# Relation rows made inside the edge loop of a graph network, TensorE's round of one block instead of two

**Trace summary.** How to read it: one execution, slowest core, us unless ns; L and a number is a source line. 1 busy time by engine, 2 the same in 40 slices (tenths; PEclk the granted TensorE clock), 3 DMA queues, 4 the chain that set the end, 5 groups by cost and what they waited for, 6 DMA issues and landing times. The chain is left out here.

```text
span 5408.4 us, 151735 instructions
## 1 busy us (share of the span) xinstructions
PE 3848.2 (71%) x53685; PEld 3301.3 (61%) x53685; DVE 4189.4 (77%) x6976; ACT 2044.7 (38%) x3339; POOL 1608.2 (30%) x1667
## 2 busy tenths in 40 slices
PE   4728888789938867888884985666666666666664
PEld 4627777568837756888882325555555555555554
DVE  7779999556688878999996337777777777777775
ACT  0016666422210014666662433333333333333331
POOL 0020000000000000000001007777777777777770
PEclk9999999789969988999996995555555555555556
DMA  1013323235616636777773986555555555555551
GB/s 34 0 46 133 129 126 133 98 133 219 226 64 221 222 115 183 214 214 213 214 213 93 397 341 149 143 144 141 144 142 142 143 141 143 143 141 145 143 141 18
DMA packets 740003, 830.96 MB, mean 154 GB/s; under 512 B 602168, under 2 KB 610085, under 8 KB 714354
## 3 DMA queue, kind: packets, MB, share of 16 engines
q1 hardware_dynamic: 685942, 719.39, 42.7%
q0 software_dynamic: 53984, 110.54, 8.2%
HBM read 636.82 MB, written 192.88 MB: 153 GB/s over the span
## 5 line engine op out<-in xcount | busy, mean ns | idle before, releaser
L2610 POOL DMA_INDIRECT a_srow<-relations,a_idx x1616 | 1550.7, 960 | 493.9 <-issue 492.7
L2755 PE MATMUL psum<-a_planes,a_hot 128*128 128x64 bf16 x12120 | 755.4, 241 | 57.6 <-DVEq L2636 53.2
L2755 PEld LDWEIGHTS psum<-a_planes,a_hot 128*128 128x128 bf16 x12120 | 685.6, 129 | 109.0 <-issue 81.1
L911 PE MATMUL psum<-lin_planes,lin_counts 125*128 125x192 bf16 x7650 | 670.4, 248 | 11.1 <-ACT lin_counts L848 5.6
L911 PEld LDWEIGHTS psum<-lin_planes,lin_counts 125*128 125x128 bf16 x7650 | 640.2, 99 | 23.8 <-issue 13.9
L2787 PE MATMUL psum<-a_weight,a_srow 128*65 128x40 f32 x3232 | 394.0, 309 | 298.9 <-ACT a_weight L2731 298.9
L749 DVE TENSOR_TENSOR lin_room<-lin_hot_iota,lin_cur 125x1024 bf16<-125x1024 bf16 (+1 forms) x742 | 581.8, 855 | 22.7 <-issue 16.2
L2787 PEld LDWEIGHTS psum<-a_weight,a_srow 128*65 128x65 f32 x3232 | 370.6, 229 | 325.2 <-issue 325.2
L2722 ACT CAST a_planes<-psum 128x768 bf16<-128x768 f32 x202 | 161.4, 799 | 1017.2 <-DVEq L2631 1007.3
L848 ACT CAST lin_counts<-psum 128x500 bf16<-128x500 f32 (+1 forms) x689 | 410.3, 710 | 285.4 <-PE psum L893 281.3
L1987 PE MATMUL psum<-e_now,e_lines 125*128 125x64 bf16 x8100 | 476.4, 193 | 42.9 <-DVE e_lines L1869 40.9
(11 more groups left out here) (418 smaller groups left out, 7034.0 us busy)
## 6 DMA issues: line engine op xcount, KB each, us to landing
e_lines<-edge_keys SPq DMA_DIRECT2D x200, 832.0 KB, 5.1
lin_counts<-count_store SPq DMA_DIRECT2D x100, 1600.0 KB, 6.2
relations<-r_rows SPq DMA_DIRECT2D x49, 2048.0 KB, 6.3
count_store<-lin_counts SPq DMA_DIRECT2D x50, 1600.0 KB, 5.2
a_win<-relations SPq DMA_DIRECT2D x808, 96.0 KB
a_keys<-pair_keys SPq DMA_DIRECT2D x202, 256.0 KB, 4.1
a_ef<-in_edge_attr_dram SPq DMA_DIRECT2D x201, 256.0 KB
a_srow<-relations,a_idx POOLq DMA_INDIRECT x1616
```

What stands on the lines that cost most here:

```text
L911: last = self.nc.tensor.matmul(lin.sum_ps[s], lin.counts[0:BLK, s, h, :], lin.planes[0:BLK, h, :], start=(h == 0), stop=(h == plan.nb - 1))
L2610: pool.indirect_dma_start(out=srow[:, b, j, 0:2 * D], out_offset=None, in_=table, in_offset=bass.IndirectOffsetOnAxis(ap=idx[:, b, j:j + 1 ...
L2755: last = nc.tensor.matmul(head_ps[b][:, j * D:(j + 1) * D], hot[:, b, c, j * P:(j + 1) * P], planes[:, b, k, q, c, :], start=(c == 0 and k ...
```

**Starting point.**

- median of 3 runs: 5414.03 us (5412.81 to 5416.46)
- the profiled execution: 5410.17 us, span 5408.4 us
- PE busy, whole span: 3848.2 us (71%)
- DVE busy: 4189.4 us (77%)
- ACT busy: 2044.7 us (38%)
- POOL busy: 1608.2 us (30%)
- edge loop: about 2084 to 2882 us of the span
- relation stage: about 2933 to 3224 us

**Computes.**

```python
def _L2_gnn_ref(x_bk_c, edge_index_batched, W, ...):        # the edge stage
    x_i, x_j = x_bk_c[row], x_bk_c[col]
    h = jnp.einsum('ec,oc->eo', jnp.concatenate((x_i, x_j - x_i), axis=1), W)
    inv = bn_gamma * jax.lax.rsqrt(bn_var + BN_EPS)
    h = h * inv + (bn_beta - bn_mean * inv)
    h = h * jax.nn.sigmoid(h)
    return jax.ops.segment_sum(h, row, num_segments=x_bk_c.shape[0])

def _L3_gnn_ref(nfeat, efeat, src, dst, etype, relation_weight, res_w1, res_w2):
    h_proj = jnp.einsum('nd,rde->rne', nfeat, relation_weight)   # the relation rows, 32 x 6250 x 64
    t_r, h_r = h_proj[etype, src], h_proj[etype, dst]
    att = jnp.sum(t_r * jnp.tanh(h_r + efeat), axis=-1)
    ...                                                      # softmax by node, weighted sum of h[src]
x = _layernorm(x + _L2_gnn_ref(x, ...), axis=-1)
x = _layernorm(x + _L3_gnn_ref(x, ...), axis=-1)
```

**Patch.** The relation stage is gone. Its work moves into the edge loop: when a block's sums are done, VectorE takes mean and variance and a first guess of the root, GpSimd refines the root in three Newton steps, makes the block's final nodes and splits them into bf16 planes, TensorE turns them (two blocks later) and makes the four products of 512 columns (three blocks later), one in each group's step, ScalarE copies them and x into a tile and issues the stores in two halves per block. TensorE's program holds one block per turn of its loop instead of two, with one bank of sums (`sum_ps`) and single buffers for the block's own planes (`now`) and the turned rows (`x_t`); the freed banks hold the turned rows and two product banks. The round that covers unfitting edges (`rest`) runs before the loop and adds to x. The relation weights are split in the ends stage, just ahead of the edge stage; the two tiles are cleared by VectorE at the start of the uncovered stage, and the attention stage loads the nodes.

```diff
@@ ends_stage: the relation weights' bf16 planes @@
+                    if g == len(parts) // 3:
+                        dve.wait_ge(w_first, 1)
+                        v.tensor_tensor(w_left[:, :], w_raw[:, :], first_w, ALU.subtract)
+                        dve.drain().then_inc(w_left_ready, 1)
+                    if g == 3 * len(parts) // 4:
+                        dve.wait_ge(w_second, 1)
+                        v.tensor_tensor(third_w, w_left[:, :], second_w, ALU.subtract)
...
+                        nc.scalar.copy(first_w, w_raw[:, :])
+                        act.drain().then_inc(w_first, 1)
+                        nc.scalar.copy(mixed_w[0:D, :], first_w[0:D, :])
...
@@ EdgeMessages.__init__ @@
-        self.now = sb("now", [P, 2, 2, PLANES * D], bf16)
+        self.now = sb("now", [BLK, 2, PLANES * D], bf16)
...
+        self.y = sb("y", [BLK, 2, 2, D], bf16)
+        self.x_t, self.ident16 = sb("x_t", [P, 2, P], bf16), sb("ident16", [P, P], bf16)
+        self.out = sb("out", [BLK, 2, plan.rel // 2, 2 * D])
...
-        self.sum_ps = [chip.psum[:, (4 + s) * CHUNK:(4 + s) * CHUNK + PLANES * D] for s in range(2)]
+        self.sum_ps = chip.psum[:, 4 * CHUNK:4 * CHUNK + PLANES * D]
+        self.back_ps = chip.psum[:, 5 * CHUNK:5 * CHUNK + P].bitcast(bf16).rearrange("p (k c) -> p k c", k=2)
+        self.product_ps = [chip.psum[0:BLK, (6 + t) * CHUNK:(7 + t) * CHUNK] for t in range(2)]
@@ EdgeMessages @@
+    def tail(self, relate):
+
+        steps = 2 * self.GROUPS
+        loops = self.plan.nb // 2
+        for n in range(steps + 5):
+            relate(loops + n // steps, n % steps)
+
+    def there(self, b):
+
+        return not isinstance(b, int) or 0 <= b < self.plan.nb
+
+    def quarter(self, h, k):
+
+        b, g = 2 * h + k // self.GROUPS, k % self.GROUPS
+        return (b - 3, g - 1) if g else (b - 4, 3)
...
+    def gpsimd(self, pool):
+        nc, plan = self.nc, self.plan
+        g = nc.gpsimd
+
+        def node(h, s):
+            b = 2 * h + s
+            row = self.x[:, bass.ds(b, 1), :].rearrange("p o d -> p (o d)")
+            mean, var, root = self.mean_var[:, s, 0:1], self.var[:, s, :], self.scale[:, s, :]
+            pool.wait_ge(self.stats_ready, b + 1)
+            pool.nop(nofuse=True)
+            for _newton in range(3):
+                g.tensor_tensor(self.step1[:, :], root, root, ALU.mult)
+                pool.drain()
+                g.tensor_tensor(self.step1[:, :], self.step1[:, :], var, ALU.mult)
+                pool.drain()
+                g.tensor_scalar(self.step1[:, :], self.step1[:, :], -0.5, 1.5, ALU.mult, ALU.add)
+                pool.drain()
+                g.tensor_tensor(root, root, self.step1[:, :], ALU.mult)
+                pool.drain()
+            node = self.node[:, s, :]
+            g.tensor_scalar(node, self.whole[:, s, :], mean, root, ALU.subtract, ALU.mult)
+            pool.wait_ge(self.back, b + 1)
+            pool.nop(nofuse=True)
+            pool.drain()
+            y = self.y[:, :, :, :]
+            g.tensor_copy(y[:, 0, 0, :], node)
+            g.tensor_copy(row, node)
+            pool.drain()
+            g.tensor_tensor(self.left[:, :], node, y[:, 0, 0, :], ALU.subtract)
+            pool.drain()
+            g.tensor_copy(y[:, 0, 1, :], self.left[:, :])
+            pool.drain()
+            g.tensor_tensor(y[:, 1, :, :], broadcast(self.left[:, :], 1, 2), broadcast(y[:, 0, 1, :], 1, 2), ALU.subtract)
+            pool.drain().then_inc(self.y_ready, 1)
+
+        with pool.Fori(0, plan.nb // 2) as h:
+            for s in range(2):
+                node(h, s)
@@ EdgeMessages.vector, scalar, tensor @@
         def take(h, s):
+            b = 2 * h + s
+            if not self.there(b):
+                return
             dve.wait_ge(self.scattered, steps * h + (G * s + 2 * G))
             dve.nop(nofuse=True)
+            row = self.x[:, bass.ds(b, 1), :].rearrange("p o d -> p (o d)")
+            v.tensor_reduce(self.block[:, :], self.sum_ps[0:BLK, :].rearrange("p (k d) -> p d k", d=D), AX.X, ALU.add)
+            dve.drain().then_inc(self.added, 1)
+            v.scalar_tensor_tensor(out=self.whole[:, s, :], in0=self.block[:, :], scalar=self.cells.verdict[0:BLK, 0:1], in1=row,
+                                   op0=ALU.mult, op1=ALU.add)
+            dve.drain()
+            v.bn_stats(self.stats[:, :], self.whole[:, s, :])
+            dve.drain()
+            v.bn_aggr(self.mean_var[:, s, :], self.stats[:, :])
+            dve.drain()
+            v.tensor_scalar(self.var[:, s, :], self.mean_var[:, s, 1:2], LN_EPS, None, ALU.add)
+            dve.drain()
+            v.tensor_single_scalar(self.halved[:, :], self.var[:, s, :].bitcast(I32), 1, op=ALU.arith_shift_right)
+            dve.drain()
+            v.tensor_scalar(self.scale[:, s, :].bitcast(I32), self.halved[:, :], -1.0, ROOT_GUESS, ALU.mult, ALU.add)
+            dve.drain().then_inc(self.stats_ready, 1)
+
+        def turned(h, s):
             b = 2 * h + s
-            v.tensor_reduce(self.block[:, :], self.sum_ps[s][0:BLK, :].rearrange("p (k d) -> p d k", d=D), AX.X, ALU.add)
-            dve.drain()
-            v.scalar_tensor_tensor(out=self.sums[:, bass.ds(b, 1), :].rearrange("p o d -> p (o d)"), in0=self.block[:, :],
-                                   scalar=self.cells.verdict[0:BLK, 0:1],
-                                   in1=self.x[:, bass.ds(b, 1), :].rearrange("p o d -> p (o d)"), op0=ALU.mult, op1=ALU.add)\
-                .then_inc(self.added, 1)
+            if not self.there(b):
+                return
+            dve.wait_ge(self.back, b + 2)
+            dve.nop(nofuse=True)
+            if not isinstance(b, int) or b >= 1:
+                dve.wait_ge(self.product, self.quarters * b)
+                dve.nop(nofuse=True)
+            v.tensor_copy(self.x_t[:, :, 0:BLK], self.back_ps[:, :, 0:BLK]).then_inc(self.xt_ready, 1)
+
+        def relate(h, k):
+            if k in (0, 4):
+                turned(h - 2 + k // 4, 1 - k // 4)
+            if k == 2:
+                take(h - 1, 1)
 
         def body(h, k, first, last):
+            if k == 2:
+                take(h - 1, 1)
+            if k == 6:
+                take(h, 0)
             if not (last and k + 2 >= steps):
                 lines(*((h, k + 2) if k + 2 < steps else (h + 1, k + 2 - steps)))
+            if k in (0, 4):
+                turned(h - 2 + k // 4, 1 - k // 4)
             places(h, k)
             left_over(h, k)
             if not (first and k < 1):
                 third_part(*self.before(h, k, 1))
-            if k == 2 and not first:
-                take(h - 1, 1)
-            if k == 6:
-                take(h, 0)
 
         v.tensor_copy(self.digits[:, :], self.wide[:, :])
-        dve.drain()
+        v.tensor_copy(self.ident16[:, :], self.chip.ident[:, :])
+        dve.drain()
+        rest.vector(dve)
         lines(0, 0)
         lines(0, 1)
         dve.sem_inc(self.third_ready, G)
+        dve.sem_inc(self.xt_ready, 1)
         self.stretch(dve, body)
-        h = plan.nb // 2 - 1
-        third_part(h, steps - 1)
-        take(h, 1)
-
-    def scalar(self, act):
+        third_part(plan.nb // 2 - 1, steps - 1)
+        self.tail(relate)
+
+    def scalar(self, act, rest):
         nc, plan, G = self.nc, self.plan, self.GROUPS
         steps = 2 * G
-        def now(h, s, b):
-            nc.scalar.copy(self.now[0:BLK, s, :, :],
+
+        def now(b):
+            nc.scalar.copy(self.now[:, :, :],
                            self.planes[0:BLK, bass.ds(b, 1), :, :, :].rearrange("p o t k d -> p (o t) (k d)")).then_inc(self.now_ready, 1)
 
-        def message(h, k):
+        def message(h, k, last):
             at = steps * h + k
             act.wait_ge(self.pre_ready, at + 1)
             act.nop(nofuse=True)
+            if k % G == G - 1 and not (last and k == steps - 1):
+                now(2 * h + k // G + 1)
             act.wait_ge(self.third_ready, at + 1)
             act.nop(nofuse=True)
             nc.scalar.activation(self.msg[:, k % G, :, :], self.pre(k), ACT.Silu)
             act.nop(nofuse=True)
             nc.scalar.copy(self.parts[:, k % G, :, 1, :], self.msg[:, k % G, :, :]).then_inc(self.second_ready, 1)
 
+        def relate(h, k):
+            b, q = self.quarter(h, k)
+            if not self.there(b):
+                return
+            half, part = divmod(q, 2)
+            act.wait_ge(self.product, self.quarters * b + q + 1)
+            act.nop(nofuse=True)
+            if part == 0:
+                if isinstance(b, int) and b == 0:
+                    act.wait_ge(self.pad_stored, 32)
+                else:
+                    act.wait_ge(self.out_stored[half], 32 * b)
+                    act.nop(nofuse=True)
+            into = self.out[:, half, part * self.per:(part + 1) * self.per, :]
+            nc.scalar.copy(into[:, :, 0:D], self.product_ps[part].rearrange("p (r d) -> p r d", d=D)).then_inc(self.taken, 1)
```

(239 more changed lines are left out.)

172 lines of the change are left out of this document (11 added, 161 removed).

**Forecast.** VectorE bounds the loop before, TensorE after. Removing 343 us and adding 235 (loop +180, covering round +14, run-out +25, clears +10, weights +6) gives 108 us less, 5306 us; predicted 5310 us, between 5255 and 5385.

**Outcome.** The kernel now needs 2.5% less time.

The changed kernel takes 5275.47 us (5274.58 to 5277.47) against 5413.42 us (5411.76 to 5416.46) on the same chip: 0.9745 of the time before, with a 95% interval of 0.9728 to 0.9762. That is 138 us less. The profiled execution has a span of 5274.1 us, 134.3 us shorter than the one before.

The account below looks back on a forecast made before the run.

Parts of the forecast that it names:

- TensorE's need in the old loop: Edge loop: TensorE's old work was put at 14.2 us a block, from its busy 89.2 of 100 us.
- TensorE becomes the bound of the loop: Edge loop: with products and turns TensorE needs 19.5 us a block, above VectorE 17.8, DMA 17 and ScalarE 16.7.
- its need: Edge loop: VectorE needs 17.8 us a block, including seven added small operations of about 0.27 us each.
- The single bank and the single buffers don't stop the loop: Edge loop: a product and a fetch, over 3 us, separate a block's last scatter from the next block's first.
- The time of a block: Edge loop: 19.7 us a block with waits, from TensorE's need of 14.2 + 5.2 + 0.1 = 19.5 us.
- the loop's growth: Edge loop: three blocks at 17.5 and 47 at 19.7 us make 978 us against 798, +180.
- The small terms: Around the edge loop: covering round +14 us, last blocks running out +25, VectorE's clears +10, splitting the weights +6.
- The round for unfitting edges: Ahead of the edge loop: the covering round of the rest moves there and adds 14 us.
- the weight planes in the ends stage: Ends stage: splitting the weights there adds 6 us.
- VectorE's two clears: Behind the edge loop: the two clears by VectorE add 10 us.
- The run-out behind the loop: Behind the edge loop: the last three blocks run out, adding 25 us.
- The way to the other side: Edge loop: GpSimd's chain or in-order waits hold the round at 22.3 us; time 5428 us; chance of slower 0.08.

**Why the prediction was right, and by which term it fell short.**

The forecast was 5310 us, 104 us less, in a range from 5255 to 5385; measured were 5275.47 us, 138 us less. The direction and the mechanism were right, and the gain was a third larger than forecast, chiefly because TensorE's need in the old loop was put 1.0 us a block too high.

**The main cause.** The relation rows' stage and what surrounded it (a layer norm over all nodes, their way to memory and back, clears, a stage boundary) took 343.1 us from the edge loop's last sums to the next stage. That is 37.1 us now, and the same products, made inside the edge loop, lengthen it by only 133.9 us, from 805.5 to 939.4. They fit so cheaply because VectorE bounded the loop before (98.7% busy, 15.9 us a block) and TensorE and DMA had room: TensorE needed 13.2 us of a block's 15.9 for its old work (counted as below), so of the 5.7 us that products and turns take only 2.9 lengthen the block, to 18.8. Of the 306.0 us saved and the 133.9 us paid, 172 us are left; small terms take 38 of them back.

**TensorE becomes the bound of the loop: right.** It is busy 100% of it, and its bursts, by the starts of their weight loads, add up to the whole 18.8 us of a block. With one more 512-column matmul in each product a block took 0.88 us more, 0.22 us each; with one fewer (the one of 64 rows) the loop fell from 911.7 to 871.2 us, first block's sums to last, and then VectorE held it at 17.9 us a block (forecast as its need: 17.8): it was 95.1% busy and waited for no other engine. With half the stores held back until the loop was over, DMA's share fell from 0.94 to 0.78 and the loop stayed (910.3 us). So a DMA share of 0.94 was not yet a bound.

**The single bank and the single buffers don't stop the loop: right.** The forecast's reason was that a product and a fetch, over 3 us, lie between a block's last scatter and the next block's first; they take 1.39 and 2.27 us. The kernel before with the round of one block, one bank of sums and single buffers alone, relation stage kept, took 1.0016 (0.9997 to 1.0035) of its time. TensorE waited 0.4 us a block for the sums to be taken there; in the changed kernel, where a product lies between as well, its trace shows no such wait.

**The time of a block: the step that missed.** The forecast put TensorE's need at 14.2 us for the old work, 5.2 for the products and 0.1 for the turns, 19.5 in all, and the round at 19.7 with waits. Measured are 18.8, without waits. The product was sized a little low (1.39 us against 1.29, so 5.6 instead of 5.2 a block). The mis-sized term is the 14.2, which came from the busy share of TensorE before, 89.2% of 15.9 us. Between its bursts of matmuls TensorE stood idle there, and the busy time that the profile gives a burst runs on past the moment at which a next burst can begin: in the timeline of the full loop a scatter shows 1.24 us of matmuls, but the next burst's weight loads start 1.02 us after it. Without a gap these ends overlap with the next burst; with gaps each is counted. Counted by the starts of weight loads in the full loop, a fetch is 2.27 us and a scatter 1.02, so four of each are 13.2 us. With the product's own 5.6 and the turns that gives the 18.8. The error is 0.9 us a block, some 41 of the 46 us by which the loop's growth was missed (133.9 instead of 180); the rest comes mostly from the old loop having been taken as 798 us, where it took 805.5 from its first `lines`. The small terms below go the other way by 20 us, so that by the traces the sum missed by 26 us (108 less forecast, 134.3 measured). The weight loads' busy time before, 511.57 of 600 us or 85.3%, would have given 13.6 us, closer to the truth.

The Trainium skill, "Perfetto Trace Analysis", section "Identifying the Most-Contended Engine", says that TensorE's matmul busy share is not a good measure of how near the engine is to its limit, and to use MFU (the share of the peak arithmetic rate) and the busy share of weight loads instead. The numbers above agree as to the weight loads, 13.6 us being nearer to 13.2 than 14.2 is; the section's reason, that pipelined instructions look smaller in the trace, is not what is seen here, where the busy time made the need look larger.

**The small terms.** The round for unfitting edges, now ahead of the loop (+13.2 us, forecast 14), the weight planes in the ends stage (+5.7, forecast 6) and VectorE's two clears (5.61 us each, +8.0 for the stage, forecast 10) came out about as sized. The run-out behind the loop was sized too short: 37.1 us from the last sums to the next stage instead of 25. There is only one tile for each half of the rows, so the last blocks wait for their own stores (ScalarE waited 4.96 us for one), and the last store must land. The attention stage took 6.5 us more, which was not forecast. The first round of its loop is the slow one, 14.2 us instead of 8.1 from VectorE's first to its second `a_differ`, and the next ones take 9.9 to 10.6 in both kernels. In the trace of the changed kernel the nodes are now loaded at the head of this stage: SyncE spends 6.93 us from 3112.69 us on issuing the second part of that load, issues the next keys at 3120.05 and the next rows after that, and VectorE then waits 2.86 us for the keys and ScalarE 7.94 us for the rows. The stage without this load was not run. The first round is as slow (14.9 to 16.5 us) in the three variants of the changed kernel (one matmul fewer to a product, one more, half of the stores held back), and 8.3 us in the kernel before with the round of one block alone. Everything up to the ends stage took 4.3 us more, and that is not the change's doing as far as is known: the two variants with one matmul fewer or more, whose program is the same up to there, reached the ends stage after 2022.3 and 2022.7 us, like the kernel before with 2022.0, though in another series of runs.

**The way to the other side, a round of 22.3 us through GpSimd's chain of small operations or in-order waits among the engines: did not happen, but GpSimd had less room than its work suggests.** It is busy 14.4 us of the 18.8 (613.33 of 800), much of it, as shown below, in waiting for VectorE. No engine waited for it in the loop.

**What to carry to other kernels.**

When a stage bound by TensorE or DMA follows a loop bound by another engine, interleaving them costs only that by which the sum on one engine exceeds the loop's old period: here 2.9 us a block for 5.7 us of added work, so that 133.9 us in the loop replaced 306.0 behind it. Size the sum from issue times in a stretch where the engine never pauses (or from the weight loads' busy share), not from matmul busy time in a stretch with gaps, where each burst carries a tail. A lagging consumer bank can be given up when other work of the same engine stands between its last write and its next first write; check that by looking for the wait in the trace, as the 0.4 us a block that showed where a fetch alone stood between. Before adding a load to a queue at the head of a stage, look at which loads stand behind it.

**What the runs showed of the hardware that was not expected.**

**GpSimd's one-element operations wait until VectorE's running operation ends.** From the trace of the changed kernel, first inside the loop, then at its end; the GpSimd lines are the Newton step's operations on 125x1 elements:

```profile
2504.50 0.20 POOL L1928 TENSOR_TENSOR e_step<-e_scale 125x1 f32<-125x1 f32 x1 [1.99 <-DVEq L2011]
2504.62 1.09 DVE L1965 TENSOR_SCALAR e_lines<-e_lines,e_own 128x3328 bf16<-128x3328 bf16 x1 [0.29 <-issue]
...
2504.84 0.91 POOL L1930 TENSOR_TENSOR e_step<-e_step,e_var 125x1 f32<-125x1 f32 x1
...
3036.02 1.01 DVE L1977 TENSOR_TENSOR e_parts<-e_msg,e_parts 128x832 bf16<-128x832 f32 x1
...
3036.31 0.78 POOL L1932 TENSOR_SCALAR e_step<-e_step 125x1 f32<-125x1 f32 x1 [0.16 <-issue]
...
3037.24 0.19 POOL L1934 TENSOR_TENSOR e_scale<-e_scale,e_step 125x1 f32<-125x1 f32 x1
3037.29 1.02 DVE L1977 TENSOR_TENSOR e_parts<-e_msg,e_parts 128x832 bf16<-128x832 f32 x1 [0.25 <-ACT e_parts L2081]
...
3037.57 0.80 POOL L1928 TENSOR_TENSOR e_step<-e_scale 125x1 f32<-125x1 f32 x1
...
3038.86 0.19 POOL L1932 TENSOR_SCALAR e_step<-e_step 125x1 f32<-125x1 f32 x1 [0.16 <-issue]
```

Started with VectorE idle, they take 0.19 us. Started while an operation of VectorE runs, they end about 0.05 us after it: the one at 3036.31 ends at 3037.09, VectorE's at 3037.03. This holds for the whole loop. Of the 512 such operations that start between 2201 and 3000 us, the 43 that start with VectorE idle take 0.19 to 0.20 us. The other 469 all start under one of VectorE's four large operations, take 0.77 to 0.98 us, and end 0.04 to 0.06 us after it. So this is a wait for the end of the operation and not a slower pace, and what it costs depends on when in VectorE's operation the small one starts. VectorE pays little: its 832-column operations take 1.028 us on the mean against 1.017 before.

The Trainium skill, "SBUF — State Buffer", section "SBUF: two separate sides", has VectorE and GpSimd share one pair of ports as an exclusive lock, held for a whole instruction; on VectorE's side an operation with two SBUF inputs takes it (against a GpSimd operation that reads SBUF), or one in a two-port mode. The trace agrees that the other one waits for the whole instruction. Three of VectorE's four large operations have two input tiles. The fourth, `lines` (L1965), has one, and no run here shows in which mode it runs.

**A matmul of 64 rows among ones of 128 costs more than one of 128.** The fifth matmul of the product has the same 512 columns, but its weight load starts only after a pause of 0.38 us, and the one behind it after 0.23. The product takes 1.39 us; four matmuls at the 0.22 us that an added one of 128 rows cost are 0.88, so by this estimate the one of 64 rows costs about 0.5 us, 2 us a block. Where a matmul of 128 rows was put in ahead of it, as the fifth, that one's weight load came without a pause and the product grew by 0.19 us to 1.58, while the pauses around the one of 64 rows stayed (0.39 and 0.23). The Trainium skill, "TensorEngine Tiling (Array Packing)", section "Key Properties", says that a change of tiling mode drains TensorE. The two pauses would fit such a drain, but no run here shows that the matmul of 64 rows is such a change. A product whose only fifth matmul is padded to 128 rows was not tried.
